# Moved cells kept in row order, and x loaded from the sync queue

### What does this kernel compute?

```python
# x: (512, 32 fields, 32 dims); W0: (32*32, 128); W1: (32*128, 128)
for W in (W0, W1):
    prev = x.shape[1]
    z = einsum('bhd,bmd->bhmd', inputs, x).reshape(b, n * prev, k)
    x = einsum('bpd,pj->bjd', z, W)
    res.append(x)
out = sum(concatenate(res, axis=1), axis=-1)     # (512, 256)
```

### What was edited?

The buffers in DRAM hold the moved cells in the row order of v1 and v2 (d_row1, d_row2) and of their turned parts (d_flip1, d_flip2), with the squares apart (d_square). The near pieces (the first eight of the staged ones) are stored once all eight are there, by transfers over 96, 64 or 32 partitions; cells of d_flip1 without a turned part are cleared in DRAM. Six reads of 128 partitions bring all back, in place of 20. The extra pieces move to the room of te, and are stored between the pieces across. The loads of x are issued by the sync queue, between the reads, in place of GpSimd. The near products on VectorE have another order, with three operations as before, and one sum less is made for ve. Renamed semaphores and counts are left out below.

```diff
...
         in_t2 = t2[:, :, :].rearrange("p (s h) n -> p s (h n)", s=8)
         in_te = te[:, :, :].rearrange("p (s h) n -> p s (h n)", s=8)
         in_gram = gram[:, :, :, :].rearrange("p c k b -> p (c k) b").rearrange("p (s h) n -> p s (h n)", s=4)
-        stages = [in_t1[:, s, :] for s in range(14)] + [in_t2[:, s, :] for s in range(4)]
+        stages = [in_t1[:, s, :] for s in range(PIECES)] + [in_te[:, 4 + s, :] for s in range(EXTRA_ROUNDS)]
+        stages += [in_t1[:, PIECES + s, :] for s in range(4)] + [in_t2[:, s, :] for s in range(4)]
         stages += [in_te[:, s, :] for s in range(4)] + [in_gram[:, s, :] for s in range(4)]
 
         v1 = sb("v1", [P, FIELDS, J])
...
         ve = sb("ve", [P, SLOTS_EACH, J])
         flip1 = sb("flip1", [P, FIELDS, J])
         flip2 = sb("flip2", [P, HALF, J])
-        moved_e = [sb(f"moved_e{k}", [P, SLOTS_EACH, J]) for k in range(2)]
+        moved_e = sb("moved_e", [P, SLOTS_EACH, J])
         w1_sb = sb("w1_sb", [P, FIELDS, J])
         w0_sb = sb("w0_sb", [P, FIELDS, FIELDS])
         te_slots = w0_sb[:, :, :].rearrange("p v h -> p (v h)").rearrange("p (c k b) -> p c k b", c=2, k=SLOTS_EACH)
...
...
         staged_ps = [te_ps] + t1_ps + t2_ps + [acc_ps[1]]
         natural_ps = t1_ps + t2_ps + [acc_ps[1], te_ps]
 
-        d_low = nc.dram_tensor("d_low", (QUARTETS, 2, FOUR, FIELDS, J), F32, kind="Internal").ap()
-        d_high = nc.dram_tensor("d_high", (2, QUARTETS, FOUR, FIELDS, J), F32, kind="Internal").ap()
-        d_far = nc.dram_tensor("d_far", (BLOCKS, FOUR, FOUR, FIELDS, J), F32, kind="Internal").ap()
-        d_far_flip = nc.dram_tensor("d_far_flip", (BLOCKS, FIELDS, FOUR, FOUR, J), F32, kind="Internal").ap()
-        d_across = nc.dram_tensor("d_across", (HALVES, EIGHT, EIGHT, HALF, J), F32, kind="Internal").ap()
-        d_across_flip = nc.dram_tensor("d_across_flip", (HALVES, HALF, EIGHT, EIGHT, J), F32, kind="Internal").ap()
+        d_row1 = nc.dram_tensor("d_row1", (P, FIELDS, J), F32, kind="Internal").ap()
+        d_flip1 = nc.dram_tensor("d_flip1", (FIELDS, P, J), F32, kind="Internal").ap()
+        d_row2 = nc.dram_tensor("d_row2", (P, HALF, J), F32, kind="Internal").ap()
+        d_flip2 = nc.dram_tensor("d_flip2", (HALF, P, J), F32, kind="Internal").ap()
+        d_square = nc.dram_tensor("d_square", (2, QUARTETS, FIELDS, J), F32, kind="Internal").ap()
         d_extra = nc.dram_tensor("d_extra", (EXTRA, FIELDS, J), F32, kind="Internal").ap()
         d_te = nc.dram_tensor("d_te", (2, X_COLS, FIELDS, SIDE_B), F32, kind="Internal").ap()
 
...
...
             def stage(i):
                 return stages[i].rearrange("p (w j) -> p w j", j=J)
 
-            def store_near(k):
-                i = NEAR + k
-                sp.wait_ge(staged_copied, i + 1)
-                for of, part in ((d_low[k], 0), (d_high[:, k], 1)):
-                    sp.dma_start(of.rearrange("w v h j -> (v h) w j"), stage(i)[:, 2 * part:2 * part + 2, :])\
-                        .then_inc(near_stored, 16)
+            near_rows = d_row1[0:64, :, :].rearrange("(n r) h j -> n (r h) j", n=QUARTETS)
+            near_flips = d_flip1[:, 0:64, :].rearrange("h (n r) j -> h n (r j)", n=QUARTETS)
+
+            def near_stage(v, w, width=1):
+                cells = t1[v * FIELDS:P, 0:2 * QUARTETS, :].rearrange("p (n a) b -> p n (a b)", n=QUARTETS)
+                return cells[:, :, w * J:(w + width) * J]
+
+            def clear_flips():
+                sp.wait_ge(xb_cleared, 1)
+                zeros = xb[0][0:FIELDS, 1:3, :, :].rearrange("p b g f -> p (b g f)").rearrange("p (n j) -> p n j", j=J)
+                for r in (3, 6):
+                    sp.dma_start(near_flips[:, :, r * J:(r + 1) * J], zeros).then_inc(flips_cleared, 16)
+
+            def store_near_rows():
+                sp.wait_ge(staged_copied, EXTRA_AT)
+                for w, v, r in ((0, 1, 0), (1, 1, 3), (2, 2, 6)):
+                    count = (FOUR - v) * FIELDS
+                    target = near_rows[:, r * FIELDS:r * FIELDS + count, :].rearrange("n p j -> p n j")
+                    sp.dma_start(target, near_stage(v, w)).then_inc(row1_stored, 16)
+
+            def store_near_flips():
+                for v, w, r in ((0, 1, 0), (1, 2, 4), (2, 3, 7)):
+                    count = FOUR - w
+                    sp.dma_start(near_flips[:, :, r * J:(r + count) * J],
+                                 near_stage(v, w, count)[0:FIELDS, :, :]).then_inc(flip1_stored, 16)
+
+            def store_squares():
+                for c, v in enumerate((0, 3)):
+                    sp.dma_start(d_square[c].rearrange("n h j -> h n j"), near_stage(v, v)[0:FIELDS, :, :])\
+                        .then_inc(square_stored, 16)
 
             def store_extra(e):
                 i = EXTRA_AT + e
...
             def store_far(k):
                 i = FAR + k
                 q, upper = divmod(k, 2)
+                rows = slice(64 + q * 16, 80 + q * 16)
                 sp.wait_ge(staged_copied, i + 1)
                 if upper:
-                    target = d_far_flip[q].rearrange("h v w j -> (h v) w j")
+                    target = d_flip1[:, rows, :].rearrange("h (v w) j -> h v (w j)", v=FOUR)
+                    sp.dma_start(target, stages[i]).then_inc(flip1_stored, 16)
                 else:
-                    target = d_far[q].rearrange("w v h j -> (v h) w j")
-                sp.dma_start(target, stage(i)).then_inc(far_stored, 16)
+                    target = d_row1[rows, :, :].rearrange("(w v) h j -> (v h) w j", w=FOUR)
+                    sp.dma_start(target, stage(i)).then_inc(row1_stored, 16)
 
             def store_across(n):
                 i = ACROSS + n
                 k = ACROSS_ORDER[n]
                 half, upper, part = k // 4, k // 2 % 2, slice(k % 2 * FOUR, (k % 2 + 1) * FOUR)
+                rows = slice(half * 64, (half + 1) * 64)
                 sp.wait_ge(staged_copied, i + 1)
                 if upper:
-                    target = d_across_flip[half, :, :, part, :].rearrange("h v w j -> (h v) w j")
+                    target = d_flip2[:, rows, :].rearrange("h (v w) j -> h v w j", v=EIGHT)[:, :, part, :]
+                    sp.dma_start(target.rearrange("h v w j -> h v (w j)"), stages[i]).then_inc(flip2_stored, 16)
                 else:
-                    target = d_across[half, part, :, :, :].rearrange("w v h j -> (v h) w j")
-                sp.dma_start(target, stage(i)).then_inc(across_flip_stored if upper else across_stored, 16)
-
-            def rows_of(of, row, step, count, width=1):
-                return bass.AP(of.tensor, of.offset + row * HJ, [[step * HJ, count], [1, width * HJ]])
-
-            def load_near():
-                sp.wait_ge(near_stored, 16 * NEAR_STORES)
-                near = (d_low, 0, 8), (d_low, 5, 8), (d_high, 2, 4), (d_high, 35, 4)
-                for i, (of, row, step) in enumerate(near):
-                    sp.dma_start(v1[i * 8:(i + 1) * 8, :, :].rearrange("p h j -> p (h j)"),
-                                 rows_of(of, row, step, QUARTETS)).then_inc(moved1_loaded, 16)
-                for m in range(2):
-                    sp.dma_start(v1[32 + m * 16:48 + m * 16, :, :].rearrange("p h j -> p (h j)"),
-                                 rows_of(d_low, 2 + m, FOUR, 2 * QUARTETS)).then_inc(moved1_loaded, 16)
-                sp.dma_start(flip1[32:64, :, :].rearrange("p h j -> p (h j)"),
-                             rows_of(d_high, 0, FOUR, 2 * QUARTETS, 2)).then_inc(moved1_loaded, 16)
-                extra = ((d_low, 1, 8), (d_high, 3, 4)), ((d_low, 4, 8), (d_high, 34, 4))
-                for m in range(2):
-                    for c, (of, row, step) in enumerate(extra[m]):
-                        sp.dma_start(moved_e[m][c * 64:(c + 1) * 64, :, :].rearrange("p h j -> p (h j)"),
-                                     rows_of(of, row, step, QUARTETS)).then_inc(ve_loaded, 16)
+                    target = d_row2[rows, :, :].rearrange("(w v) h j -> w v h j", v=EIGHT)[part, :, :, :]
+                    sp.dma_start(target.rearrange("w v h j -> (v h) w j"), stage(i)).then_inc(row2_stored, 16)
 
             def load_extra():
                 sp.wait_ge(extra_stored, 16 * EXTRA_STORES)
+                sp.wait_ge(square_stored, 16 * 2)
                 sp.dma_start(ve[:, :, :].rearrange("p h j -> p (h j)"),
                              d_extra.rearrange("e (s k) j -> (e s) (k j)", s=SLOT_GROUPS)).then_inc(ve_loaded, 16)
-
-            def load_far():
-                sp.wait_ge(far_stored, 16 * FAR_STORES)
-                sp.dma_start(v1[64:128, :, :].rearrange("p h j -> p (h j)"),
-                             d_far.rearrange("q w v h j -> (q w v) (h j)")).then_inc(moved1_loaded, 16)
-                for q in range(BLOCKS):
-                    sp.dma_start(flip1[64 + q * 16:80 + q * 16, :, :],
-                                 d_far_flip[q].rearrange("h v w j -> (v w) h j")).then_inc(moved1_loaded, 16)
-
-            def load_across():
```

(165 more changed lines are left out.)

### What did one profiled run look like?

One profiled execution on the slowest core, in us unless ns is written; L12 is line 12 of the kernel. 1 busy time (PEld: TensorE's weight loads), 2 busy tenths in 40 slices (PEclk: granted clock), 3 DMA queues, 4 the chain that ended last, 5 costly groups with the idle time before them and its releaser, 6 DMA issues.

```text
span 195.0 us, 3218 instructions
## 1 busy us (share of the span) xinstructions
PE 161.0 (83%) x1372; PEld 125.6 (64%) x1372; DVE 71.8 (37%) x123; ACT 55.7 (29%) x93; POOL 35.1 (18%) x60
## 2 busy tenths in 40 slices
PE   7999999981004809895939999999989899999993
PEld 5534459981004709781313888889989898888882
DVE  0928405700006059600199990001849490000000
ACT  2466673742000402650000000003746556100001
POOL 8972000515002000605100000000053500000000
PEclk9999999999555766997978999999999999999999
DMA  5999699996999994999998530000130300865301
GB/s 195 377 302 326 198 321 310 169 91 71 144 241 152 115 85 64 117 99 183 242 229 289 190 136 0 3 0 0 57 108 23 93 0 3 165 153 183 150 0 54
DMA packets 20047, 27.48 MB, mean 141 GB/s; under 512 B 1888, under 2 KB 14688, under 8 KB 19552
## 3 DMA queue, kind: packets, MB, share of 16 engines
q1 hardware_dynamic: 18368, 23.07, 54.9%
q0 software_dynamic: 1664, 4.20, 9.1%
HBM read 17.04 MB, written 10.22 MB: 140 GB/s over the span
## 4 chain that ended last, share of the span: by engine, by line
PE 63%; DMA 24%; SPq 5%; DVE 3%; issue 2%; POOL 1%; ACT 1%; DVEq 0%; POOLq 0%
DMA ve<-d_extra 16%; PE acc_ps L636 14%; PE t_ps L601 10%; DMA xb<-x_dims 8%; PE acc_ps L640 7%; PE t_ps L611 4%; PE te_ps L625 4%; PE acc_ps L650 4%; PE t_ps L561 3%; PE t_ps L569 3%; PE acc_ps L537 2%; PE t_ps L544 2%; SPq L206 2%; PE t_ps L582 2%; PE acc_ps L647 2%
## 5 line engine op out<-in xcount | busy, mean ns | idle before, releaser
L601 PE MATMUL t_ps<-xb,z 128*128 128x128 f32 x256 | 35.8, 298 | 22.2 <-issue 16.2
L601 PEld LDWEIGHTS t_ps<-xb,z 128*128 128x128 f32 x256 | 33.0, 208 | 25.4 <-issue 18.8
L473 ACT ACTIVATE t<-t_ps 128x512 f32<-128x512 f32 x32 | 19.0, 597 | 81.8 <-PE t_ps L601 81.8
L393 DVE TENSOR_TENSOR z<-x 128x256 f32<-128x256 f32 x16 | 10.0, 623 | 76.2 <-DMA xb<-x_dims 45.1
L636 PE MATMUL acc_ps<-t,v 128*128 128x256 f32 x128 | 28.2, 381 | 0.0
L636 PEld LDWEIGHTS acc_ps<-t,v 128*128 128x128 f32 x128 | 24.2, 190 | 4.2 <-issue 1.0
L310 POOL DMA_DIRECT2D x<-x_dims x8 | 4.7, 584 | 98.6 <-PE te_ps L625 98.6
L407 DVE TENSOR_TENSOR z<-x 128x1024 f32<-128x1024 f32 x16 | 19.5, 1216 | 0.0
L613 PE MATMUL t_ps<-xb,z 128*64 128x64 f32 x256 | 19.0, 230 | 0.0
L611 PE MATMUL t_ps<-xb,z 128*64 128x64 f32 x256 | 19.0, 230 | 0.0
L625 PE MATMUL te_ps<-xb,xe 128*48 128x128 f32 x256 | 16.8, 273 | 2.1 <-issue 1.5
(11 more groups left out here) (70 smaller groups left out, 145.1 us busy)
## 6 DMA issues: line engine op xcount, KB each, us to landing
d_te<-te SPq DMA_DIRECT2D x4, 768.0 KB, 9.8
w_sb<-w SPq DMA_DIRECT2D x8, 256.0 KB, 5.2
x<-x_dims POOLq DMA_DIRECT2D x8, 256.0 KB, 6.9
xb<-x_dims POOLq DMA_DIRECT2D x32, 64.0 KB, 6.8
gram<-d_te SPq DMA_DIRECT2D x2, 1024.0 KB, 5.9
d_low<-t SPq DMA_DIRECT2D x8, 128.0 KB, 4.1
d_high<-t SPq DMA_DIRECT2D x8, 128.0 KB, 4.0
d_far<-t SPq DMA_DIRECT2D x4, 256.0 KB, 3.2
```

What stands on the lines that cost most here:

```text
L393: dve.tensor_tensor(z1[r][:, :, 0:32].rearrange("p g (i n) -> p i g n", i=4), four, four, ALU.mult)\
L473: act.activation(t1[:, :, at:at + QUAD_B], t1_ps[quad % 3][:, :].rearrange("p (b h) -> p h b", h=FIELDS), ACT.Copy).then_inc(t1_copied, 1)
L601: last = pe.matmul(t1_ps[quad % 3][:, i * P:(i + 1) * P], z1[r][:, g, :], xb[u % 2][:, :, first + g, :], start=True, stop=True)
```

### What were the times without the change?

| | before |
|---|---|
| median of 3 runs | 196.39 us (193.19 to 197.3) |
| time of the profiled execution | 196.78 us |
| its span in the trace | 195.0 us |
| TensorE busy (its weight loads) | 161.0 us, 83% (125.6 us) |
| VectorE, ScalarE, GpSimd busy | 71.8, 55.7, 35.1 us |
| DMA packets, bytes | 20047, 27.48 MB, 141 GB/s over the span |
| packets under 2 KB | 14688 |
| mean granted TensorE clock | 0.921 |

### What did the forecast say?

Transfers, not TensorE, were taken to bound the kernel where the change acts. From 196.4 us, 23 us went for an earlier first output product and 1 us came back for queued x loads: 174 us, range 165 to 188.

### Did it help?

The kernel now needs 11.4% less time.

The changed kernel takes 172.34 us (median of 4 runs, 171.29 to 172.69) against 195.97 us before (193.19 to 197.3): the ratio is 0.886, with a 95% interval of 0.874 to 0.897. Some runs of a kernel come out in a slower state; ratios and intervals in this document compare the fast runs alone (before, the runs of 193.19 and 195.56 us), while medians are over all runs. 174 us were predicted, with a range of 165 to 188.

A forecast was written before the change was run, and what follows sets the result against it.

The forecast's parts named there:

- Narrow targets are the cost: Slow stretch from 40 us: reads filling 8 or 16 partitions each hold DMA to 91 to 118 GB/s at 0.95 busy.
- 8 MB at 229 GB/s, the last read lands near 74 us: Reads before the first output: about 8 MB pass after about 39 us, taking 35 us at 229 GB/s.
- The last cubes end near 76 us, at a reduced clock: Before the first output: x for the third and fourth unit waits behind 2 MB reads, so cubes end near 76 us.
- The natural products and their sums add 7 to 8 us: Between the last cubes and first output: 7 to 8 us, so output starts near 84 us, not 106.83 us.
- What follows takes 88 us, less 1 us lost to x in the queue: After the first output starts: 88 us of TensorE work unchanged, with 1 us added for x loads queued behind other transfers.
- The 512-byte pieces are the cost: Turned reads, rival: 6,144 small pieces keep 8 MB at about 100 GB/s, time about 209 us; chance of slower 0.07.

### Why was the prediction right?

The main cause, shown: the time went down because the reads of the moved cells fill all 128 partitions, in a form that keeps about 16 pieces in flight. With narrow transfers for these reads put back in the changed kernel (v1 in 8, 16 and 64 partitions, its turned parts in 16 and 64) and nothing else undone it took 199.92 us, against 172.34 us with the wide reads and 195.97 us before the change. Put back for v1 alone the time was 186.7 us, for the turned reads alone 182.26 us. Each edit also made several transfers of one, and in the turned reads pieces of 512 bytes of those of 2,048; these two were not tried apart from the width.

- **"Narrow targets are the cost."** Right. From 40 to 50 us and from 60 to 72 us the DMA engines were busy at a share of 0.91 and more in both kernels, but moved 91 and 118 GB/s before, 351 and 279 after. A 16 KB piece took a median of 2.09 us in the slow stretch before (40 to 70 us) and 0.61 us after. With v1 read in transfers of 8, 16 and 64 partitions it took 3.01 us among the first 32 pieces, 2.04 us among the next 32 and 1.34 us among the last 64, with 15 or more in flight for over half of the read. The forecast spoke of reads over 8 or 16 partitions; the slow stretch also held reads over 32 and 64, and the 1.34 us show that 64 partitions cost too. The Trainium skill, "SBUF — State Buffer", section "Door 1: The DMA port swizzle (why `[64,N]` ≈ `[32,N]`)", gives a reason: a transfer's rate hangs on how many of 16 ports its partitions reach, and partitions 0 to 15 reach four, 0 to 63 eight. It states 104 GB/s for the first. Here the stretch with the 16-partition turned reads moved 129 GB/s, other transfers among it, which is in line with that; no run here shows the rate of such a transfer alone. What was not in the prediction: 128 partitions alone are not enough. A full-width read written as 8 groups of 16 rows took the time to 189.69 us, since the read of v1 took 24.2 us in place of 5.6 us, with 7.4 pieces in flight on average in place of 14.2. How much of that is fewer engines and how much is pieces in flight that meet at few ports was not separated.

- **"8 MB at 229 GB/s, the last read lands near 74 us."** The mechanism was right, two terms were too low. The rate: from 50 to 60 us and from 60 to 72 us the kernel after moved 288 and 279 GB/s, from 44 to 50 us 417. 229 GB/s was read from a stretch where the turned reads still were 64 partitions wide. The last turned read was issued at 59.64 us and took about 10 us, so it landed near 69 us. The amount: the packet records have 9.6 MB from 39 to 69 us, the last stores among them, where 8 MB were allowed. 9.6 MB in 30 us are 320 GB/s; the low amount hid a part of the low rate.

- **"The last cubes end near 76 us, at a reduced clock."** They ended at 72.97 us. The clock was at its lower level of 1.2 GHz only around TensorE's gap of 7.24 us before 46.40 us (granted 0.50 from 40 to 48 us, 0.58 from 48 to 50 us), and at its full 2.4 GHz from 50 us on; no second gap of that length came. Before, TensorE stood idle for 16.24 us before 61.01 us, and the granted clock was 0.50 from 50 to 60 us and 0.64 from 60 to 72 us; the first 16 of its products behind that gap took 3.75 us, against 2.05 us at the full clock.

- **"The natural products and their sums add 7 to 8 us."** Mis-sized: they took 10.65 us (72.97 to 83.62 us), all of it TensorE. I had read the 6.2 us from the kernel before, whose chain joins the natural products only at 100.63 us, when seven of the twelve pieces had already run during the wait for the reads. This error of about 3 us and the one of 3 us in the cubes' end (76 against 72.97 us) cancel: the first output product started at 83.6 us, where 84 was forecast. That the time came so near to 174 us is luck to this extent.

- **"What follows takes 88 us, less 1 us lost to x in the queue."** It took 86.8 us. With x issued by GpSimd again and all else as after, 88.4 us followed the first output product, and the time was 175.4 us. So x on the sync queue was worth some 3 us in this kernel, where I had put a loss of 1 us; that its interval against the kernel before (0.895 to 0.910) touches the other (0.874 to 0.897) leaves the size unsure. It isn't a gain by itself: with the narrow reads put back, x stood behind them on the same queue.

- **"The 512-byte pieces are the cost"** (the way to 209 us). Its condition did not come about, so it was not tested as put. In the wide turned reads the records show 2,048-byte pieces at a median of 116 ns, not 512-byte ones; with flip1 in transfers of 16 partitions 512-byte pieces came back, at 82 ns. Per byte that is 2.8 times as long (4 x 82 / 116). A part of it is width, since over 64 partitions pieces of 512 bytes took 46 ns; what the piece size costs by itself stays open. It can't be the whole: with v1 alone read by narrow transfers, in pieces of 16 KB as before, the kernel lost 14.4 us.

- **A rival found on the way**, the spacing of the rows in DRAM (the old narrow reads took every fourth or eighth row), is out as a large cost in the one form where it was tried: read as 8 groups of 16 rows, every eighth row took 191.24 us and adjacent rows 189.69 us, one run each. The narrow reads were slow with adjacent rows too (186.7 us).

### What carries over to other kernels?

Where the DMA engines show a full busy share and a low rate, look at how many partitions each transfer fills, before its bytes or its issuing queue; a layout in DRAM that lets one transfer fill all 128 was worth the stores that it took here. Let the partition dimension of such a transfer be a single dimension on both sides: split into 8 x 16, the same read took 24.2 us in place of 5.6 us. Small loads that a busy engine waits for can share a queue with large reads if these are fast, and then belong between them (some 3 us here); behind the narrow read of v1 such a load waited 19.97 us.

### What was not expected of the hardware?

- The size of the recorded pieces of a turned read changes with its width: 2,048 bytes with 128 partitions, 512 bytes with 64 or 16, for the same cells of 512 bytes. The 64-partition one ran at 46 ns a piece, the 16-partition ones at 82 ns. What makes it so stays open.
- Stores of 512-byte pieces from SBUF to DRAM were recorded at a median of 27 ns each, a third of the 82 ns that reads of the same size took in transfers of 16 partitions.
- With x issued by GpSimd beside the wide read of v1, the 16 KB pieces took 0.77 us in place of 0.61 us, and the read 9.3 us in place of 5.6 us; in the kernel after, x of the third unit stands behind that read on the same queue and doesn't mix with it.
